# Fourth message summed per edge before the scatter; logarithms of the edge counts added in the last layer's softmax

## The edit

The fourth message no longer goes to the scatter as three products. ScalarE computes `dot1`, the first component of s1 times y1, four steps ahead; VectorE adds the other two components (`dot2`, `dot3`) and multiplies the sum by w4. The messages are six blocks instead of eight, and the scatter is eight matmuls into one bank; the sixth block uses the unscaled one-hot rows, so these have a buffer for each of two pairs. The fifth accumulator column, its flush and its transposition round after the stage go. In L3 the scores are negated, ln(count) is added with the mask ahead of the exponential, whose own row sum replaces the product with the counts; the diagonal scaling moves from VectorE to ScalarE and the copy of the transposed block from ScalarE to VectorE. Counters that nothing waits for (`s_gate_...`) are merged.

```diff
--- before.py
+++ after.py
...
@@ -1166,19 +1171,15 @@
                         pe.wait_ge(s_ohy, p * PT + i + 1)
                         pe.sem_inc(s_gate_pe, 1)
                         rows, m = ohy[:, i % OHB, :, :], msg[:, i % MSGB, :, :]
-                        main, extra = ps[i // FT % 2], ps[EXTRA_BANK]
-                        lower = ((main, 0, 0, 0), (main, 1, 0, 2), (main, 2, 0, 3), (main, 3, 0, 4), (extra, 0, 1, 5))
-                        upper_ = ((main, 0, 1, 1), (main, 1, 2, 1), (main, 2, 3, 1), (main, 3, 2, 6), (main, 3, 3, 7))
-                        for n in range(5):
-                            if n == 4 and k == 0:
-                                pe.wait_ge(s_flx, unit + 1)
-                                pe.sem_inc(s_gate_pe, 1)
-                            bank, col, y, blk = lower[n]
-                            pe.matmul(bank[0:GW, col * MUL:(col + 1) * MUL], rows[:, y, :], m[:, blk, :],
-                                      start=(k == 0 and n in (0, 4)), stop=(k == FT - 1 and n >= 3), skip_group_check=True)
-                            bank, col, y, blk = upper_[n]
-                            mm = pe.matmul(bank[GW:P, col * MUL:(col + 1) * MUL], rows[:, y, :], m[:, blk, :],
-                                           start=(k == 0 and n == 0), stop=(k == FT - 1 and n == 4), skip_group_check=True)
+                        main, plain = ps[i // FT % 2], oh[:, 2 * b + i // UT, i % UT, :]
+                        upper_ = ((rows[:, 1, :], 4), (rows[:, 2, :], 4), (rows[:, 3, :], 4), (plain, 5))
+                        for n in range(4):
+                            cols = slice(n * MUL, (n + 1) * MUL)
+                            pe.matmul(main[0:GW, cols], rows[:, 0, :], m[:, n, :],
+                                      start=(k == 0 and n == 0), stop=(k == FT - 1 and n == 3), skip_group_check=True)
+                            hot, blk = upper_[n]
+                            mm = pe.matmul(main[GW:P, cols], hot, m[:, blk, :],
+                                           start=(k == 0 and n == 0), stop=(k == FT - 1 and n == 3), skip_group_check=True)
                         mm.then_inc(s_sc, 1)
 
                     def pair(p, turn, b, more=True):
...
@@ -1212,25 +1213,21 @@
                     pair(PAIRS - 1, 0, 1, more=False)
 
                     pe.wait_ge(s_fl, NF + 2)
-                    for n in range(9):
+                    for n in range(8):
                         if n >= 4:
                             pe.wait_ge(s_mT2v if n % 2 else s_mT2a, (n - 4) // 2 + 1)
-                        for j in range(4 if n < 8 else NG):
-                            if n < 8:
-                                c, g = n // 2, (n % 2) * 4 + j
-                                mm = pe.transpose(ps[4 + n % 4][:, j * P:(j + 1) * P],
-                                                  acc[:, g * ACC_W + c * MUL:g * ACC_W + (c + 1) * MUL], ident[:, :])
-                            else:
-                                mm = pe.transpose(ps[4 + n % 4][:, j * GW:(j + 1) * GW],
-                                                  acc[0:GW, j * ACC_W + 4 * MUL:(j + 1) * ACC_W], ident[0:GW, 0:GW])
+                        for j in range(4):
+                            c, g = n // 2, (n % 2) * 4 + j
+                            mm = pe.transpose(ps[4 + n % 4][:, j * P:(j + 1) * P],
+                                              acc[:, g * ACC_W + c * MUL:g * ACC_W + (c + 1) * MUL], ident[:, :])
                         mm.then_inc(s_mT2, 1)
-                    pe.wait_ge(s_mT2a, 5)
+                    pe.wait_ge(s_mT2a, 4)
                     pe.wait_ge(s_mT2v, 4)
                     for c in range(NB):
                         nodes = slice(c * P, (c + 1) * P)
                         for m in range(4):
                             if m == 0:
-                                terms = ((mT[:, 0, 0, nodes], 0), (mT[:, 3, 1, nodes], 1), (mT4[:, nodes], 1))
+                                terms = ((mT[:, 0, 0, nodes], 0), (mT[:, 3, 1, nodes], 1))
                             else:
                                 terms = ((mT[:, m - 1, 1, nodes], 0), (mT[:, m, 0, nodes], 1))
                             for n, (t, half) in enumerate(terms):
...
@@ -1260,6 +1256,15 @@
                             act.wait_ge(s_mc, p * COPIES + COPIES - 1)
                             act.activation(h3[0][:, b, :], hC[:, :], ACT.Copy).then_inc(s_mc, 1)
 
+                    def first_term(p, b, i):
+
+                        act.wait_ge(s_sg[i], p * 16 + 16)
+                        if not isinstance(p, int) or p * PT + i >= DOTB:
+                            act.wait_ge(s_dot2, p * PT + i - DOTB + 1)
+                            act.sem_inc(s_gate, 1)
+                        act.activation(dot1[:, i % DOTB, :], sg[:, i, MUL:2 * MUL], ACT.Copy,
+                                       scale=rb[:, b, i, R_Y + 1:R_Y + 2]).then_inc(s_dot1, 1)
+
                     def rows(p, b, i):
 
                         u, k = divmod(i, UT)
@@ -1268,12 +1273,16 @@
                         if not isinstance(p, int) or p * PT + i >= OHB:
                             act.wait_ge(s_sc, p * PT + i - OHB + 1 + 2)
                         for m in range(4):
-                            ins = act.activation(ohy[:, i % OHB, m, :], oh[:, u, k, :], ACT.Copy,
+                            ins = act.activation(ohy[:, i % OHB, m, :], oh[:, 2 * b + u, k, :], ACT.Copy,
                                                  scale=rb[:, b, i, R_Y + m:R_Y + m + 1])
                         ins.then_inc(s_ohy, 1)
 
                     def pair(p, b, more=True):
                         for i in range(PT):
+                            if i + AHEAD < PT:
+                                first_term(p, b, i + AHEAD)
+                            elif more:
+                                first_term(p + 1, 1 - b, i + AHEAD - PT)
                             if i + 2 < PT:
                                 rows(p, b, i + 2)
                             elif more:
...
@@ -1352,31 +1360,36 @@
                         if not isinstance(p, int) or p > 0:
                             dve.wait_ge(s_ohy, (p * 2 + u - 1) * UT)
                             dve.sem_inc(s_gate_dve, 1)
-                        dve.tensor_tensor(oh[:, u, :, :], iota[:, None, 0:GW].to_broadcast([P, UT, GW]),
+                        dve.tensor_tensor(oh[:, 2 * b + u, :, :], iota[:, None, 0:GW].to_broadcast([P, UT, GW]),
                                           rb[:, b, u * UT:(u + 1) * UT, R_DST:R_DST + 1].to_broadcast([P, UT, GW]), ALU.is_equal)\
                             .then_inc(s_oh2, 1)
 
-                    def messages(p, turn, i):
+                    def messages(p, turn, b, i):
 
                         feat, w, out_ = sg[:, i, :], ps[W_BANK + i % 4], msg[:, i % MSGB, :, :]
                         if not isinstance(p, int) or p * PT + i >= MSGB:
                             dve.wait_ge(s_sc, p * PT + i - MSGB + 1 + 2)
                         dve.wait_ge(s_sg[i], turn * 16 + 16)
                         dve.wait_ge(s_w, p * PT + i + 1)
+                        dve.wait_ge(s_dot1, p * PT + i + 1)
                         dve.sem_inc(s_gate_dve, 1)
-                        dve.tensor_tensor(out_[:, 0:2, :], w[:, 0:2 * MUL].rearrange("p (a v) -> p a v", a=2),
+                        dve.scalar_tensor_tensor(dot2[:, i % DOTB, :], feat[:, 2 * MUL:3 * MUL], rb[:, b, i, R_Y + 2:R_Y + 3],
+                                                 dot1[:, i % DOTB, :], ALU.mult, ALU.add).then_inc(s_dot2, 1)
+                        dve.tensor_tensor(out_[:, 0:NBLK - 1:4, :], w[:, 0:2 * MUL].rearrange("p (a v) -> p a v", a=2),
                                           feat[:, None, 0:MUL].to_broadcast([P, 2, MUL]), ALU.mult)
-                        dve.tensor_tensor(out_[:, 2:, :].rearrange("p (a m) v -> p a m v", a=2),
-                                          w[:, 2 * MUL:].rearrange("p (a v) -> p a v", a=2)[:, :, None, :].to_broadcast([P, 2, 3, MUL]),
-                                          feat[:, MUL:].rearrange("p (m v) -> p m v", m=3)[:, None, :, :].to_broadcast([P, 2, 3, MUL]),
-                                          ALU.mult).then_inc(s_msg, 1)
+                        dve.wait_ge(s_dot2, p * PT + i + 1)
+                        dve.sem_inc(s_gate_dve, 1)
+                        dve.scalar_tensor_tensor(dot3[:, i % 2, :], feat[:, 3 * MUL:4 * MUL], rb[:, b, i, R_Y + 3:R_Y + 4],
+                                                 dot2[:, i % DOTB, :], ALU.mult, ALU.add).then_inc(s_dot3, 1)
+                        dve.tensor_tensor(out_[:, 1:4, :], w[:, None, 2 * MUL:3 * MUL].to_broadcast([P, 3, MUL]),
+                                          feat[:, MUL:].rearrange("p (m v) -> p m v", m=3), ALU.mult)
+                        dve.wait_ge(s_dot3, p * PT + i + 1)
+                        dve.tensor_tensor(out_[:, 5, :], w[:, 3 * MUL:], dot3[:, i % 2, :], ALU.mult).then_inc(s_msg, 1)
 
```

(64 more changed lines are left out.)

## What the kernel has to compute

```python
# layer 2, on 512 nodes and 16384 edges (receivers sorted), MUL = 128
s0, s1 = x0[sender], x1[sender]                      # (E, 128), (E, 128, 3)
y0, y1 = edge_attrs[:, 0:1], edge_attrs[:, 1:4]
p1 = w1 * s0 * y0                                    # w1..w4: output of the edge network, (E, 128) each
p2 = (w2 * s0)[:, :, None] * y1[:, None, :]
p3 = w3[:, :, None] * s1 * y0[:, None, :]
p4 = w4 * jnp.einsum('eum,em->eu', s1, y1) / SQRT3
m0 = jnp.concatenate([p1, p4], axis=-1)
m1 = jnp.concatenate([p2, p3], axis=1)
msg0 = segment_sum(m0, receiver); msg1 = segment_sum(m1, receiver)
...
# layer 3, twice (4 heads of 256), then relu and a final projection to 512
e = leaky_relu(a_src[src] + a_dst[dst], 0.2)
m = segment_max(e, dst)
e = exp(e - m[dst])
s = segment_sum(e, dst)
alpha = e / (s[dst] + 1e-16)
out = segment_sum(alpha[:, :, None] * h[src], dst)
```

## The kernel as it stood

| | |
|---|---|
| Time before, median of 3 | 1134.22 us (1132.74 to 1137.79) |
| Profiled execution: own time, span | 1134.61 us, 1132.9 us |
| TensorE matmuls busy (page) | 1058.1 us, 93% |
| VectorE busy | 689.1 us, 61% |
| ScalarE busy | 455.6 us, 40% |
| GpSimd busy | 429.4 us, 38% |
| Scatter matmuls, lower line L1177 | 182.0 us, 1440 records, 278 ns each |
| Scatter matmuls, upper line L1180 | 182.1 us, 1440 records, 278 ns each |
| Messages L1369, 768 elements | 135.9 us, 144 records, 944 ns each |
| Messages L1367, 256 elements | 59.5 us, 144 records, 413 ns each |
| Scaled one-hot rows L1271 | 148.4 us, 576 records, 335 ns each |

### One profiled run, no edit

The page is one execution under the profiler, slowest core; times in us unless marked ns, Lnnn a source line. Parts: engine busy times, 40 slices in busy tenths (PEclk is TensorE's granted clock), DMA queues, the critical chain, the costliest instruction groups (busy, mean ns, idle before and its releaser), DMA issues. The chain is left out here.

```text
span 1132.9 us, 23007 instructions
## 1 busy us (share of the span) xinstructions
PE 1058.1 (93%) x7149; PEld 756.3 (67%) x7181; DVE 689.1 (61%) x1739; ACT 455.6 (40%) x1139; POOL 429.4 (38%) x347
## 2 busy tenths in 40 slices
PE   4999979889999999999949999999999989999998
PEld 2444457768787887887736767776777846954883
DVE  8759879845215125124267888888888748714753
ACT  3010049823123023023035666666666416712650
POOL 5777777024172271280026554565455000000000
PEclk9999989989999999999968999999999989999999
DMA  8010000022032032120036666666556120000000
GB/s 283 10 47 9 9 10 8 1 112 75 1 111 74 3 108 74 37 74 0 1 88 182 177 185 177 169 177 165 152 156 157 28 75 1 1 1 0 2 1 37
DMA packets 66716, 84.29 MB, mean 74 GB/s; under 512 B 37937, under 2 KB 41073, under 8 KB 66418
## 3 DMA queue, kind: packets, MB, share of 16 engines
q1 hardware_dynamic: 51058, 44.43, 12.8%
q0 software_dynamic: 15616, 39.34, 12.8%
HBM read 78.29 MB, written 5.44 MB: 74 GB/s over the span
## 5 line engine op out<-in xcount | busy, mean ns | idle before, releaser
L1177 PEld LDWEIGHTS bank<-msg,ohy 128*64 128x64 f32 x1440 | 156.2, 138 | 52.3 <-issue 52.3
L1068 POOL DMA_INDIRECT shared<-xup_dram,rb x144 | 137.1, 952 | 126.4 <-DVE msg L1369 54.3
L1177 PE MATMUL bank<-msg,ohy 128*64 128x128 f32 x1440 | 182.0, 278 | 2.4 <-issue 2.1
L1180 PE MATMUL bank<-msg,ohy 128*64 128x128 f32 x1440 | 182.1, 278 | 0.0
L1271 ACT ACTIVATE ohy<-oh,rb 128x64 f32<-128x64 f32 x576 | 148.4, 335 | 27.0 <-DVE oh L1355 16.9
L1180 PEld LDWEIGHTS bank<-msg,ohy 128*64 128x64 f32 x1440 | 156.2, 138 | 0.0
L294 POOL DMA_INDIRECT records<-rec,pos_i x128 | 136.6, 1068 | 40.7 <-issue 39.7
L1369 DVE TENSOR_TENSOR msg<-bank,shared 128x768 f32<-128x768 f32 x144 | 135.9, 944 | 0.0
L336 PE MATMUL bank<-ohs,ohd 128*128 128x512 bf16 x480 | 110.9, 383 | 4.9 <-DVE ohs L529 3.2
L336 PEld LDWEIGHTS bank<-ohs,ohd 128*128 128x128 bf16 x512 | 50.4, 99 | 65.6 <-DVE ohs L529 4.8
L172 POOL TENSOR_SCALAR wA_hi<-stage 128x2048 fp32r<-128x2048 f32 x7 | 13.4, 1914 | 167.1 <-PE bank L736 167.1
(11 more groups left out here) (277 smaller groups left out, 2249.6 us busy)
## 6 DMA issues: line engine op xcount, KB each, us to landing
w_sb<-in_L_gnn_W_dram SPq DMA_DIRECT2D x12, 512.0 KB
stage<-in_L_gnn_Wq_dram SPq DMA_DIRECT2D x4, 1024.0 KB, 5.1
stage<-in_L_gnn_Wk_dram SPq DMA_DIRECT2D x4, 1024.0 KB
stage<-in_L_gnn_Wv_dram SPq DMA_DIRECT2D x4, 1024.0 KB, 5.1
stage<-in_L_gnn_Wskip_dram SPq DMA_DIRECT2D x4, 1024.0 KB
stage<-in_L_gnn_Wlin_dram SPq DMA_DIRECT2D x4, 1024.0 KB, 5.2
shared<-xup_dram,rb POOLq DMA_INDIRECT x144, 3.7
records<-rec,pos_i POOLq DMA_INDIRECT x128
```

The lines of the kernel that those rows point to most:

```text
L1068: pool.indirect_dma_start(sg[:, i, :], None, xup_dram.ap()[:, :], bass.IndirectOffsetOnAxis(ap=rb[:, b, i, R_SRC:R_SRC + 1].bitcast(I32), ...
L1177: pe.matmul(bank[0:GW, col * MUL:(col + 1) * MUL], rows[:, y, :], m[:, blk, :], start=(k == 0 and n in (0, 4)), stop=(k == FT - 1 and n >= ...
L1180: mm = pe.matmul(bank[GW:P, col * MUL:(col + 1) * MUL], rows[:, y, :], m[:, blk, :], start=(k == 0 and n == 0), stop=(k == FT - 1 and n == ...
```

## Measured

Slower: a run takes 1.7% more time than it did.

| | before | after |
|---|---|---|
| median of 3 | 1134.22 us | 1152.49 us (1152.03 to 1157.6) |
| span of the profiled execution | 1132.9 us | 1150.8 us |
| message stage, first to last scatter record (start to start) | 597.6 to 892.8: 295.2 us | 601.1 to 916.8: 315.7 us |
| the same per pair (by 18) | 16.4 us | 17.5 us |

The ratio is 1.0168, with a 95% interval of 1.0111 to 1.0226: the kernel became slower, by between 1.1 and 2.3%. The spans differ by 17.9 us. They divide into +3.5 us ahead of the first scatter, +20.5 us in the message stage, and -6.1 us behind it.

The account below looks back on a forecast made before the run. TensorE was taken to bound the message stage, with VectorE just under it; 22 us there after a discount for their nearness, about 2 us after it and 1 us in the last layer gave 1134 - 25 = 1109 us, range 1098 to 1130.

Parts of the forecast that it names:

- TensorE bounds the stage before and would need 14.9 us per pair after: Message stage: TensorE, busy 189.64 of 190 us, is the limit; a pair falls from 16.6 to 14.9 us.
- The scatter's gain: Message stage: one of five matmul pairs per step goes, 1.75 us per pair, 31 us over 18 pairs if nothing else binds.
- A pair of VectorE takes 14.3 us: Message stage: 8 messages of 1.40 us, 4 flushes of 0.60, 2 one-hots of 0.34; just under TensorE's 14.9 us.
- the price of an addition: VectorE's messages: about 0.20 us for a 128 element operation, read from start-to-start times of 256 and 768 elements and flush additions.
- if the new waits hide behind the operation between: VectorE's messages: condition for 1.40 us per step, that the added waits cost no time of their own.
- The strongest way to the other side: VectorE's dependent operations do not overlap, 0.15 us more each, three per step: pair 17.9 us, kernel about 1157 us; slower 0.08.
- 0.5 us per pair for coupling: Message stage: taken off the gain because TensorE and VectorE are so near each other, leaving 1.25 x 18 = 22 us.
- ScalarE fits: Message stage: ScalarE, busy 125 of 190 us, takes one more operation per step, estimated 0.3 us, tightening its edge network turn.
- 3 us behind the stage: After the message stage: a transposition round and its copy go, about 2 us; last layer's fills shorten, 1 us or so.

## Afterwards

### Why the prediction was wrong

The forecast was 1109 us, faster; the kernel took 1152.49 us. The main cause is that VectorE became the limit of the message stage: it needed 17.5 us for a pair of eight steps where the forecast gave it 14.3. The largest part of the excess, 1.8 of 3.2 us, stands ahead of the accumulator flush (the addition of a finished PSUM bank to the sums in SBUF), where VectorE's queue loads an address. With that load moved earlier the kernel took 1141.05 us, and with GpSimd's subtraction cut to 8 elements as well, which leaves out a part of the result, 1122.03 us, less than the 1134.22 us before the change.

**TensorE bounds the stage before and would need 14.9 us per pair after: right.** With VectorE's two additions left out and GpSimd's subtraction cut to 8 elements, the kernel took 1104.43 us, TensorE was busy 178.65 of 180 us and a pair took 14.7 us. The scatter's gain was there, 295.2 - 265.0 = 30.2 us where 31 was forecast. It did not show because TensorE was made to wait.

**A pair of VectorE takes 14.3 us: the step that failed.** The forecast added it up from the starts of VectorE's operations. The starts in the trace after give these terms:

| term of a pair | forecast us | measured us |
|---|---|---|
| eight messages | 8 x 1.40 = 11.2 | 8 x 1.52 = 12.2 |
| four flushes | 2.4 | 2.4 |
| two one-hots | 0.7 | 0.7 |
| openings ahead of the flushes | 0 | 4 x 0.45 = 1.8 |
| additions held by GpSimd | 0 | 8 x (0.387 - 0.342) = 0.4 |
| sum | 14.3 | 17.5, of 17.5 |

The first miss is the price of an addition. It was taken to be 0.20 us, read down from operations of another kind (plain products and sums of two tensors, one of them in PSUM); from start to start it took 0.26 us. Two of these make 0.12 us per step, 1.0 us per pair. The place of the operands does not explain it: the comparison that makes the one-hot rows has 256 elements and both tensors in SBUF and took 0.33 to 0.34 us from start to start, and so did the product of 256 elements with one tensor in PSUM. The additions also multiply by a scalar per partition; whether that is the 0.06 us no run shows. The Trainium skill gives, in "Perfetto Trace Analysis", section "Optimizing Scalar/DVE Operations", about 60 ns of overhead per VectorE operation on SBUF and about 125 on PSUM. These two operations do not agree with a difference of 65 ns.

The second miss is larger. The forecast said "if the new waits hide behind the operation between". They do hide between the operations of a message, where no gap stands. But they also keep the queue from running ahead. The last product can be handed over only when the second addition (`dot3`) is done; then the queue has to load the flush's address, with about 1.0 us from there to the flush and less than 0.6 us of work left to cover it. That is 0.45 us, 72 times, 32 us of VectorE's time. Issuing the load ahead of the wait for the first addition (`dot2`) took the openings away and 11.4 us off the median; 0.8 us per pair, some 14 us, went back to the third miss. With the two additions and their waits left out and the load in its old place, the flush followed without an opening wherever TensorE was not late (0.20 us from start to start); so the waits, and not the load alone, are the cause.

The third miss, 0.4 us per pair at first, grew once the second was out of the way. The additions are VectorE operations with two tensors in SBUF. With the load moved earlier, one that met GpSimd's subtraction, which reads two tensors in SBUF, took 1.77 us instead of 0.34 and ended just behind the subtraction. Every other VectorE operation of a step reads PSUM, and none of these was stretched. The one-hot comparison, twice a pair, reads SBUF alone, and it was held too. Its lines from 610 to 870 us (ns minimum/median/maximum) in the kernel before, with the additions left out, and with the additions left out and the subtraction cut:

```profile
L1355 DVE TENSOR_TENSOR oh<-iota,rb x32: 405/412/1375, 611.6 to 866.7; 128x256 f32<-128x256 f32 x32
L1363 DVE TENSOR_TENSOR oh<-iota,rb x32: 403/414/2143, 615.6 to 861.5; 128x256 f32<-128x256 f32 x32
L1365 DVE TENSOR_TENSOR oh<-iota,rb x34: 414/415/417, 616.0 to 858.7; 128x256 f32<-128x256 f32 x34
```

In the kernel before only these two operations of a pair could be held in this way, and one of 32 was; so it was all but free of this. The Trainium skill states the rule in "SBUF — State Buffer", section "Who interferes with whom": a VectorE instruction with two SBUF inputs contends with a GpSimd instruction that reads SBUF, and the order of issue decides which of them is blocked. The trace agrees that the two contend: with the subtraction cut to 8 elements no first addition was over 0.352 us. The order it does not show, as the held addition's record starts 0.32 us ahead of the subtraction's. With the subtraction alone cut the kernel took 1150.42 us, within the noise of the kernel after. With the load moved as well it was worth 1141.05 - 1122.03 = 19 us.

**The strongest way to the other side: right in size, wrong in mechanism.** It said that each dependent operation would cost 0.15 us more because it does not overlap its forerunner, a pair of 17.9 us and 1157 us. The dependent operations do overlap: the second addition starts 0.33 us after the 256 element product ahead of it, as the next product did before the change (0.34 us). The time came near by another road, and the chance of 0.08 for slower was too small.

**0.5 us per pair for coupling: not where the miss lay.** The discount was meant for two engines near each other, which hold each other up. With the load moved and the subtraction cut the pair took 15.6 us, 0.7 above TensorE's forecast 14.9; but VectorE's own operations make 15.3 of it (12.2 + 2.4 + 0.7), so coupling and whatever the moved load still costs have 0.3 us between them.

**ScalarE fits: right in the steady stretch, wrong at the start.** ScalarE was busy 143.83 of 190 us. But the first four of its new operations stand ahead of its first one-hot rows, and each waits for a gather. The timeline of ScalarE after, at the start of the stage, and under it TensorE's first scatter matmul:

```profile
595.33 0.40 ACT L1265 ACTIVATE dot<-shared,rb 128x128 f32<-128x128 f32 x1 [5.19 <-DMA shared<-xup_dram,rb]
596.82 0.40 ACT L1265 ACTIVATE dot<-shared,rb 128x128 f32<-128x128 f32 x1 [1.09 <-DMA shared<-xup_dram,rb]
598.28 0.40 ACT L1265 ACTIVATE dot<-shared,rb 128x128 f32<-128x128 f32 x1 [1.05 <-DMA shared<-xup_dram,rb]
599.49 0.40 ACT L1265 ACTIVATE dot<-shared,rb 128x128 f32<-128x128 f32 x1 [0.81 <-DMA shared<-xup_dram,rb]
599.80 2.00 ACT L1276 ACTIVATE ohy<-oh,rb 128x64 f32<-128x64 f32 x8
```

```profile
601.10 0.45 PE L1178 MATMUL bank<-msg,ohy 128*64 128x128 f32 x1 [7.17 <-ACT ohy L1276]
```

Before, ScalarE wrote these rows from 590.85 us on. The first scatter moved from 597.6 to 601.1 us, 3.5 us that the forecast did not have; VectorE had the first message ready at 597.6 us. No run tried a shorter lead.

**3 us behind the stage: right for what the change did, which is 4 of the 6.1 us measured.** From the last scatter to the last layer's first transposition 1.5 us went (forecast 2). The last layer outside its first projection gave about 2.6 (forecast 1), and its part of the change alone, on the kernel before, 2.9 us in the medians (ratio 0.9975). The other 2.0 us lie in the first projection, which ran partly at the lower of the two clocks before (granted 0.50 of full speed, 1.2 GHz, at 916 to 920 us) and at 0.96 at the same place after; that is not the change's work as such.

What stays open: with the load moved and the subtraction cut the stage is still 281.2 - 265.0 = 16 us longer than where TensorE bounds it. Some 11 us of that are VectorE's own operations, 18 x (15.3 - 14.7), the additions among them, and no run moved these elsewhere. No run kept the whole subtraction and took it out of the additions' way.

### What to carry to other kernels

An operation added to an engine that is not the limit must be priced with what it does to the engine's queue. A wait between two of its own operations cost nothing here where another operation of 0.33 us or more stood between, but it stopped the queue from running ahead, and the address load behind it came into the open, 0.45 us each time; issue such loads ahead of the wait. Before splitting a product that reads PSUM into operations that read two tensors in SBUF, look for GpSimd operations that read SBUF at the same time. Here one subtraction of 1.28 us made an addition of 0.34 us last up to 2.1 us. Cutting it short was worth 2 us of the kernel's time, within the noise, while VectorE had openings, and 19 us once it had none.

### What the runs showed of the hardware

- A load of one address register in VectorE's queue took 0.30 us, and about 1.0 us passed from its first register operation to the start of the operation that uses the address.
- A VectorE addition with two SBUF tensors, 0.34 us long, took 1.77 us beside a GpSimd subtraction recorded as 1.29 us, and up to 2.1 us elsewhere. It started 0.32 us before the subtraction's record and was held all the same. The time lies in the addition's own record and in no wait.
- A one-hot comparison with both tensors in SBUF, 0.41 us long, took up to 2.1 us in the same way; with the subtraction cut none took over 0.44 us.
- A 128 element VectorE operation took 0.26 us from start to start as a multiplication by a scalar per partition and addition, all in SBUF, and 0.20 us as a product with one tensor in PSUM. At 256 elements a comparison in SBUF and a product with one tensor in PSUM both took 0.33 to 0.34 us.
- The earlier load and the cut subtraction are worth more together (34.5 us of the stage) than one by one (13.1 and 5.3 us).
